# Query and key part buffers that outlive the projection, the stores' wait in the attention, and weight fetches behind group 2's loads

**Trace summary.** The page is one execution under the profiler, slowest core; times in us unless marked ns, Lnnn a source line. Parts: engine busy times, 40 slices in busy tenths (PEclk is TensorE's granted clock), DMA queues, the critical chain, the costliest instruction groups (busy, mean ns, idle before and its releaser), DMA issues. The chain is left out here.

```text
span 1701.3 us, 40162 instructions
## 1 busy us (share of the span) xinstructions
PE 1414.2 (83%) x12204; PEld 753.7 (44%) x12205; DVE 1137.5 (67%) x2703; ACT 865.4 (51%) x1382; POOL 639.6 (38%) x988
## 2 busy tenths in 40 slices
PE   4569999999997658899486899999999956599882
PEld 2323333333332537787432333333333326387772
DVE  7668888888882872222285888888888748622224
ACT  2307777777775013333253377777777740233333
POOL 3302322223221217777443122322222223277774
PEclk9759999999998558999755699999999985599996
DMA  4952222221213201111368122121222132011116
GB/s 149 306 204 66 66 67 61 75 61 61 75 54 104 64 13 46 50 51 51 88 224 288 33 74 64 61 74 58 72 61 67 44 102 76 10 49 51 49 51 162
DMA packets 146063, 143.86 MB, mean 85 GB/s; under 512 B 21136, under 2 KB 130896, under 8 KB 145744
## 3 DMA queue, kind: packets, MB, share of 16 engines
q1 hardware_dynamic: 135952, 123.89, 24.0%
q0 software_dynamic: 9216, 18.89, 4.0%
q10 hardware_dynamic: 832, 0.33, 0.1%
HBM read 71.47 MB, written 70.78 MB: 84 GB/s over the span
## 5 line engine op out<-in xcount | busy, mean ns | idle before, releaser
L932 DVE TENSOR_REDUCE ab_ways<-ab_ring 128x1 f32<-128x512 f32 (+2 forms) x576 | 363.9, 686 | 50.6 <-PE ab_ring L823 29.9
L932 DVE TENSOR_REDUCE aa_ways<-aa_ring 128x1 f32<-128x512 f32 (+2 forms) x576 | 363.8, 686 | 50.5 <-PE aa_ring L823 30.0
L761 ACT ACTIVATE aa_prob<-aa_st 128x1024 f32<-128x1024 f32 (+3 forms) x384 | 296.0, 809 | 90.9 <-PE aa_st L852 85.6
L761 ACT ACTIVATE ab_prob<-ab_st 128x1024 f32<-128x1024 f32 (+3 forms) x384 | 296.2, 809 | 89.8 <-PE ab_st L852 84.3
L725 POOL TENSOR_SCALAR_AFFINE_SELECT ab_prob<-ab_prob 128x512 f32<-128x512 f32 x128 | 81.2, 634 | 297.8 <-ACT ab_prob L761 297.8
L725 POOL TENSOR_SCALAR_AFFINE_SELECT aa_prob<-aa_prob 128x512 f32<-128x512 f32 x128 | 81.2, 634 | 297.4 <-ACT aa_prob L761 297.4
L870 PE MATMUL aa_pv<-aa_prob,v 128*32 128x512 f32 (+3 forms) x1536 | 164.3, 500 | 1.4 <-POOL aa_prob L725 1.0
L870 PE MATMUL ab_pv<-ab_prob,v 128*32 128x512 f32 (+3 forms) x1536 | 164.3, 500 | 1.4 <-POOL ab_prob L725 1.0
L848 PE MATMUL ab_st<-qL,kL 48*128 48x512 bf16 (+3 forms) x768 | 131.1, 331 | 1.7 <-ACT ab_prob L761 1.1
L848 PE MATMUL aa_st<-qL,kL 48*128 48x512 bf16 (+3 forms) x768 | 130.8, 330 | 1.5 <-ACT aa_prob L761 1.1
L852 PE MATMUL ab_st<-qS,kS 48*128 48x512 bf16 (+3 forms) x768 | 130.8, 326 | 0.0
(11 more groups left out here) (314 smaller groups left out, 2445.6 us busy)
## 6 DMA issues: line engine op xcount, KB each, us to landing
qL<-qL_parts SPq DMA_DIRECT2D x128, 96.0 KB
kL<-kL_parts SPq DMA_DIRECT2D x128, 96.0 KB
attention_rows<-aa_oT SPq DMA_DIRECT2D x32, 256.0 KB, 2.0
attention_rows<-ab_oT SPq DMA_DIRECT2D x32, 256.0 KB, 2.0
qS<-qS_parts SPq DMA_DIRECT2D x128, 48.0 KB
kS<-kS_parts SPq DMA_DIRECT2D x128, 48.0 KB
w<-in_w SPq DMA_DIRECT2D x2, 2048.0 KB, 11.9
xnT<-attention_rows SPq DMA_DIRECT2D x8, 512.0 KB, 6.2
```

The source lines that it names most:

```text
L761: nc.scalar.activation(prob[u % PBUF][:, ROWG * x:ROWG * (x + 1), 0:n], st[bank][:, :, 0:n], ACT.Exp, scale=SCALE).then_inc(st_free, 1)
L932: nc.vector.tensor_reduce(dst, src, AX.X, ALU.max).then_inc(ring_free, 1)
```

**Old kernel.**

| what | value |
|---|---|
| median time of 3 runs | 1704.51 us (1702.31 to 1704.57) |
| the profiled execution | 1703.06 us, span 1701.3 us |
| busy share of the span | TensorE 83%, VectorE 67%, ScalarE 51%, GpSimd 38% |
| TensorE idle before attention a's first matmul | 14.1 us, until 95.67 us |
| granted TensorE clock, 96 to 110 us; 121 to 129 us | 0.50; 0.50 |
| granted TensorE clock, 130 to 131 us; 141 to 216 us | 1.00; 1.00 |
| issue of the first send of a second half: groups 0, 1, 2 | 124.25, 152.27, 178.44 us |
| DMA busy share, 119 to 127 us; 127 to 129 us; 129 to 131 us | 0.95 to 1.03; 0.65; 0.04 |
| w1 and w2, issue to landing | 11.9 us (median of the two) |

**Task.**

```python
x = x + attn_a(layernorm(x))   # 16 heads of 8, causal; q, k, v, o projections with LoRA
x = x + ffn(layernorm(x))      # router, best 2 of 8 experts, 128 -> 512 -> 128 with gelu
x = x + attn_b(layernorm(x))   # the same attention with k and v from a gelu latent of 32
x = x + ffn(layernorm(x))      # the same expert weights

def attn(q, k, v):             # each head
    s = q @ k.T / sqrt(8); s = where(causal, s, -inf)
    return softmax(s) @ v
```

**Change tried.** The four part buffers and the four semaphores that count their stores move into an object that lives as long as the kernel. They are not cleared between the layers, so the second layer waits for higher counts. SyncE no longer waits at the end of the projection for its last stores; it waits in the attention, in group 0, ahead of the loads of group 2. The `later` transfers are issued behind group 0's step and group 2's loads, no longer ahead of group 0's step. To make room in SBUF the reciprocal of the softmax sums is written over the sums.

```diff
+class Parts:
+    def __init__(self, nc, ctx):
+        self.buffers = [ctx.enter_context(nc.sbuf_tensor(f"parts{i}", [P, PARTS, CH], BF16)) for i in range(4)]
+        self.stored = [[ctx.enter_context(nc.semaphore(f"stored{s}_{i}")) for i in range(2)] for s in range(2)]
+
+    def wait(self, eng, s, i, layer, chunks):
+        eng.wait_ge(self.stored[s][i], 16 * STORES[s] * (layer * (NT // CH // 2) + chunks))
+
+    def wait_all(self, eng, layer, chunks):
+        for s in range(2):
+            for i in range(2):
+                self.wait(eng, s, i, layer, chunks)
...
 # project
-        parts = [sb(f"parts{i}", [P, PARTS, CH], BF16) for i in range(4)]
+        parts, stored = moved.buffers, moved.stored
...
-        stored = [[sem(f"stored{s}_{i}") for i in range(2)] for s in range(2)]
...
-        spent += [qk_ready, first_done, rest_done, second_done, third_done, *stored[0], *stored[1],
-                  v_ready, v_copied, l_ready, l_done]
+        spent += [qk_ready, first_done, rest_done, second_done, third_done, v_ready, v_copied, l_ready, l_done]
...
                     if c >= 2:
-                        act.wait_ge(stored[s][c % 2], 16 * STORES[s] * (c // 2))
+                        moved.wait(act, s, c % 2, layer, c // 2)
...
                 if c == 4:
-                    for s in range(2):
-                        for i in range(2):
-                            sp.wait_ge(stored[s][i], 16 * STORES[s])
+                    moved.wait_all(sp, layer, 1)
...
-            for s in range(2):
-                for i in range(2):
-                    sp.wait_ge(stored[s][i], 16 * STORES[s] * (N // 2))
...
 # Results
-        self.nc.vector.reciprocal(self.inverse[:, first:end, :], self.sums[:, first:end, :]).then_inc(self.inverted, end - first)
+        self.nc.vector.reciprocal(self.sums[:, first:end, :], self.sums[:, first:end, :]).then_inc(self.inverted, end - first)
...
 # attention
             send(0, 0)
-            for dst, src in later:
-                sp.dma_start(dst, src).then_inc(later_in, 16)
...
             def step_and_load(g, par, first):
                 step(g, par, first, False)
+                if first:
+                    moved.wait_all(sp, layer, NT // CH // 2)
                 sp.wait_ge(st_ready, use_base(g) + use_at("scores", (LOW_KEYS_LAST, SLOTS - 1), False) + 1)
                 load(g + 2, par, 0)
...
             step_and_load(0, 0, True)
+            for dst, src in later:
+                sp.dma_start(dst, src).then_inc(later_in, 16)
             with sp.Fori(0, GROUPS // 2 - 2) as i:
```

More of the change, by code:

```diff
@@ L338, in load_group @@
                                           [[S, n], [ROWG * n * S, SLOTS], [1, CH]])).then_inc(loaded[half][par], 16)
+class Parts:
[8 more added lines that the diff above has]
+                self.wait(eng, s, i, layer, chunks)
 def project(nc, tag, x, xn, xnT, ident, x_in, results, v_sb, k, loaded, wq, wk,
-            wv, bq, bk, bv, latent, spent):
+            wv, bq, bk, bv, latent, spent, moved, layer):
     N = NT // CH
@@ L533, in __init__ @@
         self.nc, self.o_dram, self.r_dram = nc, k["o_dram"], k["r_dram"]
-        self.cT, self.spread, self.sums, self.inverse = k["cT"], k["spread"], k["sums"], k["inverse"]
+        self.cT, self.spread, self.sums = k["cT"], k["spread"], k["sums"]
         self.o_copied, self.stored, self.inverted = sem("o_copied"), sem("o_stored"), sem("inverted")
@@ L552, in invert @@
         dve.wait_ge(self.sums_in, 16 * end)
-        self.nc.vector.reciprocal(self.inverse[:, first:end, :], self.sums[:, first:end, :]).then_inc(self.inverted, end - first)
+        self.nc.vector.reciprocal(self.sums[:, first:end, :], self.sums[:, first:end, :]).then_inc(self.inverted, end - first)
     def put_inverse(self, sp, b):
         sp.wait_ge(self.inverted, b + 1)
-        sp.dma_start(bass.AP(self.r_dram.tensor, b * H * S, [[P, P], [1, P]]), self.inverse[:, b, :]
+        sp.dma_start(bass.AP(self.r_dram.tensor, b * H * S, [[P, P], [1, P]]), self.sums[:, b, :]
                      ).then_inc(self.inverse_out, 16)
@@ L574, in scale, with attention @@
         engine.tensor_tensor(self.cT[:, cols], self.cT[:, cols], self.spread[:, cols], ALU.mult).then_inc(self.scaled, 1)
-def attention(nc, tag, v_sb, results, k, loaded, later, later_in, spent):
+def attention(nc, tag, v_sb, results, k, loaded, later, later_in, spent, moved, layer):
     SCALE = float(HD) ** -0.5
@@ L1455, in hybrid_block @@
         r_dram = nc.dram_tensor("attention_sums", (B, H, S), F32).ap()
-        sums, inverse = sb("sums", [P, B, P]), sb("inverse", [P, B, P])
+        sums = sb("sums", [P, B, P])
+        moved = Parts(nc, ctx)
         qL, qS = ([sb(f"{n}{i}", [P, 2, SLOTS, CH], BF16) for i in range(2)] for n in ("qL", "qS"))
@@ L1481, in hybrid_block @@
                   "ones_row": ones_row, "qL": qL, "qS": qS, "kL": kL, "kS": kS, "v": v}
-        consts.update(o_dram=o_dram, r_dram=r_dram, sums=sums, inverse=inverse, cT=xnT[:],
+        consts.update(o_dram=o_dram, r_dram=r_dram, sums=sums, cT=xnT[:],
                       spread=xn[:].rearrange("p t d -> p (t d)"))
@@ L1571, in hybrid_block @@
             project(nc, "pa", x, xn, xnT, ident, x_in, None, v_sb, consts, loaded[0],
-                    wA["q"][:], wA["k"][:], wA["v"][:], None, None, None, None, spent)
-            attention(nc, "aa", v_sb, results[0], consts, loaded[0], later, later_in, spent)
+                    wA["q"][:], wA["k"][:], wA["v"][:], None, None, None, None, spent, moved, 0)
+            attention(nc, "aa", v_sb, results[0], consts, loaded[0], later, later_in, spent, moved, 0)
         close_attention(nc, "oa", results[0], x, xn, xnT, xn_dram, wA["o"][:], None, router[:], top, at, ident)
@@ L1578, in hybrid_block @@
             project(nc, "pb", x, xn, xnT, ident, None, (gate, y_dram), v_sb, consts, loaded[1],
-                    b_wq[:], b_wku[:, 0:D], b_wku[:, D:2 * D], b_bq[:, 0:1], b_bk[:, 0:1], b_bv, {"wkd": b_wkd, "bkd": b_bkd}, spent)
-            attention(nc, "ab", v_sb, results[1], consts, loaded[1], [], later_in, spent)
+                    b_wq[:], b_wku[:, 0:D], b_wku[:, D:2 * D], b_bq[:, 0:1], b_bk[:, 0:1], b_bv, {"wkd": b_wkd, "bkd": b_bkd}, spent, moved, 1)
+            attention(nc, "ab", v_sb, results[1], consts, loaded[1], [], later_in, spent, moved, 1)
         close_attention(nc, "ob", results[1], x, xn, xnT, xn_dram, b_wo[:], b_bo, router[:], top, at, ident)
```

**Estimate beforehand.** SyncE's store queue was taken to bound the kernel before the attention, TensorE inside a full-clock attention group. Freed waits -4, stall +11 and low clock +7 gave +14 us: 1718 us, range 1701 to 1726.

**Effect.** Change in run time: +0.54%.

The changed kernel took 1713.07 us, median of 5 runs (1710.8 to 1713.47), against 1704.51 us for the kernel before (1700.93 to 1704.89, 5 runs). The ratio is 1.0054, 95% interval 1.0039 to 1.0068: slower, by about 9 us. The profiled execution's span grew from 1701.3 to 1711.7 us, by 10.4 us.

The account below looks back on a forecast made before the run.

Parts of the forecast that it names:

- The freed ends of the projections: End of both projections: removing the final store wait, 1.8 and 2.4 us, saves up to 4.2 us, both on the path.
- The wait placed in group 0, at no cost: After group 0's scores: the moved wait meets stores that landed long before and costs nothing.
- The send of group 1's second half: Group 1, attention a: send starts at about 157.2, lands near 169 behind two 2 MB weights; TensorE stalls about 11 us.
- The condition that the queue keeps order: Group 1's send: if its queue keeps order behind the two weights, it lands near 169 and TensorE stalls.
- About 7 us for the low clock behind the gap: Behind TensorE's stall in group 1: some 25 us at the low clock lose 7 us or so (estimate).
- Sum: Whole kernel: -4 for the waits, +11 for the stall, +7 for the low clock, together +14 us.
- The strongest way to the other side: Group 1: send not held, 2 to 3 us late, clock kept; about 1702 us, or 1700 if hidden; chance of faster 0.12.

**Why the prediction came true on the whole, and where it was off.**

The changed kernel took 1713.07 us against 1704.51 us. The main cause: TensorE stood still for 12.3 us in group 1 of attention a, for a 12 KB send of maxima rows that had been issued behind 4 MB of expert weights. With the fetches alone moved the kernel took 1.0099 of the time before; with the store wait alone moved, 0.9972; with the store wait moved and the same weights put behind the send instead of ahead of it, 0.9974.

- **The freed ends of the projections, up to 4.2 us, all on the path: right.** The traces show 1.8 and 2.3 us. With only that part the kernel took 0.9972 (0.9963 to 0.9982) of the time before, 4 us less in the medians.
- **The wait placed in group 0, at no cost: right.** With the store wait alone moved, TensorE has no wait for a send up to 300 us, and the gain is whole.
- **The send of group 1's second half, issued at about 157 us behind the weights, and a stall of TensorE of about 11 us: right, if a little small.** It was issued at 156.50 us, the stall was 12.3 us, and the matmuls that needed the send began at 168.78 us, where the prediction had it land near 169. Half of the stall came from the weights ahead of the send and half from the issues of the eleven small fetches ahead of both: with only the weights moved it was 6.2 us.
- **The condition that the queue keeps order: too narrow.** The send does not only wait within its queue. With the weights in ScalarE's queue, the first of them issued 0.3 us ahead of the send, TensorE waited 7.0 us; with both in SyncE's queue, and the send issued 4 us before its need, 6.2 us. In both TensorE was released 12.9 us after the first weight fetch's issue. The obstacle is the work that the DMA engines have in hand, from whatever queue. The page "DMA: Bandwidth & Descriptors" of the Trainium skill says in the section "Queues, rings and completion order" that each DMA engine takes turns between queues only when it has drained a whole packet of descriptors. By that rule a small transfer in another queue can stand behind large pieces of the weights. The 7.0 us wait is consistent with it and no more: the send gained nothing by its own queue, and no run here shows where the engines switch. The page "Trainium Kernel Development and Optimization" of the Trainium skill states under "Key Constraints" that the queues of SyncE, ScalarE and GpSimd run on the same 16 DMA engines, and that issuing from several saves only issue time. The trace agrees: the second queue saved no waiting (7.0 against 6.2 us).
- **About 7 us for the low clock behind the gap: the step that failed.** It cost 2.1 us. The clock did fall to 0.50 in the gap, but only 4.8 us of work were done at it, 168.8 to 173.6 us, where the prediction took 25 us. The prediction had carried over the 34 us for which the clock stays at 0.50 at the start of attention a, a stretch in which TensorE was busy 28.8 of 33.9 us and waited on VectorE time and again. Behind the stall TensorE had its work in hand and was never idle. In the other runs with a stall it was not idle at the low clock either, and the clock was back at 1.00 after 3.6 us (a stall of 13.8 us, the fetches alone moved), 3.7 us (6.2 us, only the weights late), 6.3 us (8.5 us, the weights from ScalarE's queue) and 9.5 us (7.0 us, the same at the send). That the denser work made the difference to the 34 us is argued and not shown, and what set 3.6 against 9.5 us stays open. The price of each us was 0.43 us (2.1 of 4.8), not the third that was predicted; TensorE was busy all of that stretch, VectorE and ScalarE less than half of it. The length was overestimated about fivefold. The prediction's own product is a little off as well: a third of 25 us is 8 us and not 7.
- **Sum.** Predicted -4 + 11 + 7 = +14 us, 1718 us. The traces give -4 + 12 + 2 = +10 us, and the runs 1713.07 us, a ratio of 1.0054, about 9 us. The overestimate is the clock term, 7 us against 2.
- **The strongest way to the other side,** a small send that isn't held behind the weights, did not come about in any arrangement with the weights ahead of it. In the kernel before, the same 4 MB went ahead of group 0's send (issued at 124.25 us) and did no harm: the DMA engines ran empty between 127 and 129 us, and unit 4 began only at 131.7 us.

What stays open is how the DMA engines divide their time between the two queues, and at which point of its way the small send is held. Both of its ends lie in SBUF.

**What to carry to other kernels.**

A bulk prefetch was free here only where no transfer with a near deadline was issued behind it. Look up, for every small transfer that an engine waits for, what bytes are issued ahead of it and when those land, and put the bulk right behind the last urgent one. Here moving two issues by 2.5 us, to behind the send, turned a loss of 0.3% into a gain of 0.3%, and another queue did not help. A wait for stores at the end of a stage can be moved to the first point at which the buffers or the data are really needed, and here it gave back what it showed in the list of waits: 1.8 and 2.4 us there, 4 us in the median with only that part changed.

**What the runs showed of the hardware.**

- A small transfer (two sends of 6 KB), issued from 0.3 us after the first of two 2 MB fetches in another queue, released its reader about 11 us after its last issue (issued 149.1 to 150.6 us, TensorE released at 161.8 us). A 256 KB store issued behind it took 10.8 us to land instead of 2.1 us. In the kernel before, and in the two runs with the weights ahead of group 0 or behind the send, TensorE never waited for such a send.
- The time that the granted clock stayed at 0.50 behind a gap did not follow the gap's length, with TensorE at work without a pause: 4.8 us behind a 12.3 us gap, 3.6 us behind 13.8 us, 3.7 us behind 6.2 us, 6.3 us behind 8.5 us, 9.5 us behind 7.0 us. At the start of attention a, with TensorE busy 28.8 of 33.9 us, it stayed at 0.50 for 34 us.
- ScalarE sent off a DMA before its earlier arithmetic had run: a fetch written behind group 0's last exponential was issued at 145.48 us, while that exponential began at 145.93 us.
